# Two attentions and two feed-forward layers: one block for the projections with the first maxima, one block for the dense layers in between

## What was changed

The semaphores are cleared by five engines instead of one. The tables and the projections become one block of 16 units (512 rows and half of the heads each); variants that are never read for a chunk are zeroed once instead of computed; the bf16 middle part is made by ACT and the low part by POOL. The first pair's parts are loaded within the block, its 128 maxima tiles run beside units 5 to 15, and the next pair's first 26 follow them. In the last pair DVE does the two steps of the diagonal units straight from PSUM, in place of ACT's copy and POOL's two operations. The three dense stages become one block, written out without loops; there, residuals are added by PE through an identity matmul, PSUM is read by ACT, both norms are applied by ACT, and PE, ACT and DVE do the output projection 8 tiles ahead of the feed-forward. The feed-forward's up result has one buffer in PSUM (three banks) instead of two.

```diff
-                for n, sem in mine.items():      # all by pool
+    def clear(eng, share):
+        for n, sem in flat[share::5]:
...
+def parts_of(u):
+    chunk = u % QB
+    return [KEY] + ([LEFT] if chunk else []) + ([RIGHT] if chunk < QB - 1 else []) + [RAW]
+def tiles_behind(u, step):
+    many = (GROUPS - WITH_TILES) * STEPS          # 16, 5, 8
+    n = (u - WITH_TILES) * STEPS + step
+    return range(TILES * n // many, TILES * (n + 1) // many) if u >= WITH_TILES else range(0)
...
 stage_prologue, sync
+                for u in range(GROUPS):
+                    sp.wait_ge(s["low"], up_to(parts_upto(u + 1)))
+                    sp.wait_ge(s[f"out{u % 2}"], up_to(64 * (u // 2)))
+                    for i in range(4):
+                        sp.dma_start(dst.rearrange("v e d t -> d (v e) t"), ...)
...
+                    if u == QB:
+                        sp.wait_ge(s["out1"], up_to(64 * 2))
+                        load_p1(sp, Pair(0, 0))
+                    if u == QB + 3:
+                        load_p2(sp, Pair(0, 0))
+                    if u == QB + 5:
+                        load_p1(sp, Pair(0, 1))
...
 stage_prologue, tensor
+                    if u == WITH_TILES:
+                        pe.wait_ge(sa["p1load0"], up_to(192))
+                    for step in range(STEPS):
+                        if step < TPC and u % (2 * QB) >= QB:
+                            values(u, step)
+                        if step in (TPC, TPC + 1) and u + 1 < GROUPS:
+                            project(u + 1, step - TPC)
+                        for n in tiles_behind(u, step):
+                            tile(n, 0, n)
...
 stage_prologue, pool and vector
+                def low(u):
+                    for i, var in enumerate(parts_of(u)):
+                        pool.wait_ge(s["mid"], up_to(parts_upto(u) + i + 1))
+                        pool.tensor_tensor(part[:, u % QB, var, 2, :], full[:, u % FULLS, var, :], part[:, u % QB, var, 1, :], ALU.subtract)
...
+                    for step in range(STEPS):
+                        if step < len(parts_of(u)):
+                            split(u, step)
+                        if step >= TPC and u % (2 * QB) >= QB:
+                            values(u, step - TPC)
+                        for n in tiles_behind(u, step):
+                            tile(n, 0, n)
...
 stage_attention, vector
+                        elif kind == "score" and not nxt and s_unit(n)[2]:
+                            dve.tensor_tensor(tb[:, k % DIAGS], ps_s[:, n % 2], toep[...], ALU.mult).then_inc(s["copied"], 1)
+                            dve.tensor_tensor(tb[:, k % DIAGS], tb[:, k % DIAGS], mb[...], ALU.add).then_inc(s["less"], 1)
...
 stage_dense, tensor
+                def up(i):
+                    pe.wait_ge(s["h"], up_to(i))
+                    pe.wait_ge(s["xsev"], up_to(2 * (c + 1)))
...
+                for i in range(NT):
+                    c, t = divmod(i, TPC)
+                    if t == TPC - 1 and c + 1 < CHUNKS:
+                        turn_rows(c + 1, min(NT, i + FAR))
+                    if i + FAR < NT:
+                        turn_heads(i + FAR, turned)
+                    if t < TPC - 1 and i + 1 < NT:
+                        up(i + 1)
+                    if i:
+                        turn_hidden(i - 1)
+                    if i + FAR < NT:
+                        out_rows(i + FAR, turned)
+                    if t == TPC - 1 and i + 1 < NT:
+                        up(i + 1)
+                    if i:
+                        down(i - 1)
...
 stage_dense, vector
+                for i in range(NT):
+                    dve.wait_ge(s["silu"], up_to(i + 1))
+                    dve.tensor_tensor(h[:], sg[:, i % 2], ps_u[:, F:2 * F], ALU.mult).then_inc(s["h"], 1)
...
+                    for k in range(QS):
+                        quantize_hidden(i, k)
...
+                    if c + 1 < CHUNKS:
+                        for k in range(*QSTEPS[t]):
+                            quantize_rows(c + 1, k)
```

More of the change, by code:

```diff
@@ L64, in open_sems @@
     s = {stage: {n: ctx.enter_context(nc.semaphore(stage + n)) for n in names.split()} for stage, names in SEMS.items()}
+    flat = [(n, sem) for mine in s.values() for n, sem in mine.items()]
+    def clear(eng, share):
+        for n, sem in flat[share::5]:
+            eng.sem_clear(sem)
+            if n not in FROM_ZERO:
+                eng.sem_inc(sem, 1)
     with nc.Block() as block:
@@ L67, in _ @@
         def _(pool):
-            for mine in s.values():
-                for n, sem in mine.items():
-                    pool.sem_clear(sem)
-                    if n not in FROM_ZERO:
-                        pool.sem_inc(sem, 1)
+            clear(pool, 0)
+        @block.vector
+        def _(dve):
+            clear(dve, 1)
+        @block.scalar
+        def _(act):
+            clear(act, 2)
+        @block.tensor
+        def _(pe):
+            clear(pe, 3)
+        @block.sync
+        def _(sp):
+            clear(sp, 4)
     return {stage: dict(mine, passed=s["all_"]["passed"]) for stage, mine in s.items()}
@@ L78, in up_to @@
     return n + 1
[L81 to L167, removed]
@@ L468, in ring_use, with place, parts_upto, scaled_upto @@
     return out
-def stage_attention(nc, g, a):
+GROUPS = 2 * B * QB
+FULLS = 3
+WITH_TILES = 5
+STEPS = 8
+PBANKS = 2
+def place(u):
+    return u // (2 * QB), u // QB % 2, u % QB
+def parts_of(u):
+    chunk = u % QB
+    return [KEY] + ([LEFT] if chunk else []) + ([RIGHT] if chunk < QB - 1 else []) + [RAW]
+def parts_upto(u):
+    return sum(len(parts_of(n)) for n in range(u))
+def scaled_upto(u):
+    return parts_upto(u) - 2 * u
+def tiles_behind(u, step):
+    many = (GROUPS - WITH_TILES) * STEPS
+    n = (u - WITH_TILES) * STEPS + step
+    return range(TILES * n // many, TILES * (n + 1) // many) if u >= WITH_TILES else range(0)
@@ new lines, in pair_loads, with load, load_p1, load_p2 @@
+def pair_loads(g, s, p1, p2):
+    def load(sp, dst, var, into, j, sem):
+        for r, n in RUNS:
+            first = 0 if var == KEY else Q_PARTS[r]
+            for hh in range(2):
+                src = g["scr"][j.c:j.c + 1, var, first:first + (n if var == KEY else 1),
+                               hh * HD:(hh + 1) * HD].rearrange("a e d t -> (a e) d t")
+                if var != KEY and n > 1:
+                    src = src.broadcast_to([n, HD, T])
+                sp.dma_start(dst[HD * r:HD * (r + n), hh, into, :], src).then_inc(sem, 16)
+    def load_p1(sp, j):
+        for into, var in enumerate((RAW, KEY)):
+            load(sp, p1[j.par], var, into, j, s[f"p1load{j.par}"])
+    def load_p2(sp, j):
+        for hh in range(2):
+            for r, part in enumerate(Q_PARTS):
+                src = g["scr"][j.c:j.c + 1, RAW:RIGHT + 1, part, hh * HD:(hh + 1) * HD, :]
+                sp.dma_start(p2[j.par][HD * r:HD * r + HD, hh, RAW:RIGHT + 1, :],
+                             src.rearrange("a v d t -> d (a v) t")).then_inc(s[f"p2load{j.par}"], 16)
+        load(sp, p2[j.par], KEY, KEY, j, s[f"p2load{j.par}"])
+    return load_p1, load_p2
@@ new lines, in store_maxima, with load_maxima @@
+def store_maxima(sp, g, s, mt, mparts):
+    for r, n in RUNS:
+        part = mparts[:, Q_PARTS[r], :].unsqueeze(1).broadcast_to([2 * TB, n, P])
+        sp.dma_start(g["m6"][r:r + n].rearrange("r a p -> a r p"), part).then_inc(s["mstore"], 16)
+    sp.dma_start(g["mrow"], mt[:]).then_inc(s["mstore"], 16)
+def load_maxima(sp, g, s, buf, sem):
+    for qb in range(QB):
+        cols = slice(qb * CH, (qb + 1) * CH)
+        src = g["m6"].rearrange("r (h t) p -> r h (t p)", h=2)[:, :, cols]
+        for var in (LEFT, RIGHT):
+            sp.dma_start(buf[ROWS + qb:ROWS + AUG:QB, :, var, cols], src).then_inc(s[sem], 16)
@@ L581, in body @@
                     if this is None:
-                        load_p1(nxt)
-                        load_p1(nxt.plus(1))
-                        load_p2(nxt)
-                        load_v(nxt)
-                        turned_max(nxt, slot_of("first", "turn", None) + 1)
+                        load_rows(nxt)
+                        for hh in range(2):
+                            sp.dma_start(p2[1][ROWS:ROWS + AUG, hh, KEY, :],
+                                         g["w6"].rearrange("r q t -> (r q) t")).then_inc(s["waug"], 16)
+                        sp.wait_ge(s["setup"], up_to(2))
                         return
@@ L642, in body @@
                             qb, kb, diag = s_unit(n)
+                            if n == 0 and this.c == 1:
+                                pe.wait_ge(s["waug"], up_to(64))
                             if n == 0:
@@ L774, in body @@
                             mine = place_in(EXP_ORDER, n, SCORE_ORDER)
-                            if SCORE_ORDER[(mine - 1) % TB] == "d":
+                            if SCORE_ORDER[(mine - 1) % TB] == "d" and nxt:
                                 k = diag_count(mine - 1)
```

(208 more changed lines are left out.)

1037 lines of the change are left out of this document (494 added, 543 removed).

## What the kernel has to compute

```python
# x: (2, 2048, 256), 16 heads of 16
def _L0_attn_ref(x, Wq, bq, Wk, bk, Wv, bv, Wo, bo, alpha):
    q, k, v = heads(x @ Wq.T + bq), heads(x @ Wk.T + bk), heads(x @ Wv.T + bv)
    scores = jnp.einsum('bqhd,bkhd->bhqk', q, k) * scale
    scores = scores * jnp.exp(-alpha * lag)          # lag = |i - j|
    out = einsum('bhqk,bkhd->bqhd', softmax(scores), v)
    return out @ Wo.T + bo
def _L0_ffn_ref(x, w_gate, w_up, w_down):            # 256 -> 704 -> 256
    # fp4_linear: both operands quantized in blocks of 16 along the last dim
    h = jax.nn.silu(fp4_linear(x, w_gate)) * fp4_linear(x, w_up)
    return fp4_linear(h, w_down)
x = _layernorm(x + _L0_attn_ref(x, ...))
x = _layernorm(x + _L0_ffn_ref(x, ...))
x = _layernorm(x + _L1_attn_ref(x, ...))             # linear attention
x = _layernorm(x + _L1_ffn_ref(x, ...))              # 8 experts, top 2
```

## Where the time went without the edit

| | us |
|---|---|
| median of 3 runs | 3683.9 (3662.7 to 3696.17) |
| profiled execution, its own time | 3656.15 |
| its span in the profile | 3654.5 |
| tables, projections and loads of the first pair, about | 0 to 275 |
| maxima tiles alone, about | 275 to 375 |
| the last pair without tiles beside it, about | 1785 to 1887 |
| feed-forward weights, about | 1887 to 1960 |
| output projection, about | 1960 to 2125 |
| feed-forward, about | 2125 to 2462 |

### Its profile

The page is one execution under the profiler, slowest core; times in us unless marked ns, Lnnn a source line. Parts: engine busy times, 40 slices in busy tenths (PEclk is TensorE's granted clock), DMA queues, the critical chain, the costliest instruction groups (busy, mean ns, idle before and its releaser), DMA issues. The chain is left out here.

```text
span 3654.5 us, 67295 instructions
## 1 busy us (share of the span) xinstructions
PE 3093.8 (85%) x22820; PEld 1725.1 (47%) x22821; DVE 2528.3 (69%) x6769; ACT 1738.5 (48%) x2072; POOL 1445.1 (40%) x745
## 2 busy tenths in 40 slices
PE   3619999999999999999953378887999996999997
PEld 1301333333333333333313244444666665999995
DVE  5739999999999999999516767773555554333334
ACT  2300788888888888888861112221222222211112
POOL 2320677877777878777850000000001102111110
PEclk8855999999999999999986689998999997999998
DMA  2852333333443333333013100003000003555555
GB/s 77 225 148 55 83 86 86 87 87 86 87 86 85 84 85 81 84 84 84 31 27 62 34 18 18 11 0 108 13 13 18 20 13 119 186 177 184 179 181 184
DMA packets 197622, 308.68 MB, mean 84 GB/s; under 512 B 86224, under 2 KB 142384, under 8 KB 195184
## 3 DMA queue, kind: packets, MB, share of 16 engines
q1 hardware_dynamic: 188576, 282.09, 29.6%
q0 software_dynamic: 7632, 22.16, 1.7%
q10 hardware_dynamic: 1152, 1.05, 0.1%
HBM read 238.91 MB, written 62.13 MB: 82 GB/s over the span
## 5 line engine op out<-in xcount | busy, mean ns | idle before, releaser
L702 DVE CUSTOM_DVE_ANT_0 ps_r<-ps_r,toep 128x512 f32<-128x512 f32 x2048 | 1353.0, 717 | 129.3 <-PE ps_r L635 89.2
L791 ACT ACTIVATE prob<-ps_s,csc 128x1024 f32<-128x1024 f32 x768 | 831.1, 1120 | 142.3 <-PE ps_s L657 120.6
L635 PE MATMUL ps_r<-p 96*128 96x512 bf16 x2048 | 740.5, 400 | 89.0 <-DMA p<-scr_scratch 74.8
L749 POOL TENSOR_TENSOR tb<-tb,toep 128x1024 f32<-128x1024 f32 x256 | 606.6, 2369 | 407.6 <-ACT tb L781 369.4
L657 PE MATMUL ps_s<-p 120*128 120x512 bf16 (+1 forms) x2048 | 610.7, 380 | 32.7 <-ACT tb L781 25.7
L752 POOL TENSOR_TENSOR tb<-tb,mb 128x1024 f32<-128x1024 f32 x256 | 605.7, 2366 | 20.1
L673 PE MATMUL ps_o<-prob,vp 128*32 128x256 f32 x8192 | 548.2, 385 | 1.9 <-ACT prob L788 1.5
L635 PEld LDWEIGHTS ps_r<-p 96*128 96x128 bf16 x2048 | 197.6, 97 | 562.6 <-DVE mp L702 341.5
L781 ACT ACTIVATE tb<-ps_s 128x1024 f32<-128x1024 f32 x256 | 263.7, 1030 | 174.7 <-PE ps_s L657 173.3
L673 PEld LDWEIGHTS ps_o<-prob,vp 128*32 128x32 f32 x8192 | 213.6, 109 | 270.2 <-issue 177.8
L657 PEld LDWEIGHTS ps_s<-p 120*128 120x128 bf16 (+1 forms) x2048 | 189.3, 98 | 244.6 <-ACT tb L781 63.8
(11 more groups left out here) (304 smaller groups left out, 3263.0 us busy)
## 6 DMA issues: line engine op xcount, KB each, us to landing
moe_w<-in_W_dram SPq DMA_DIRECT2D x79, 1024.0 KB, 11.8
p<-scr_scratch SPq DMA_DIRECT2D x288, 192.0 KB
mb<-mrow_scratch SPq DMA_DIRECT2D x16, 2048.0 KB, 8.3
scr_scratch<-part SPq DMA_DIRECT2D x64, 384.0 KB, 6.0
p<-scr_scratch SPq DMA_DIRECT2D x96, 128.0 KB
moe_pt<-slots_scratch SPq DMA_DIRECT2D x72, 132.0 KB, 2.1
vscr_scratch<-vsb SPq DMA_DIRECT2D x2, 4096.0 KB, 15.9
vp<-vscr_scratch SPq DMA_DIRECT2D x16, 512.0 KB, 22.9
```

The costliest lines, as they stand in the source:

```text
L635: pe.matmul(ps_r[:, bank, :], buf[:, hh, 0, qt * P:(qt + 1) * P], buf[:, hh, 1, kc * CH:(kc + 1) * CH], start=True, stop=True)\
L702: dve.tensor_tensor_reduce(ps_r[:, bank, :], ps_r[:, bank, :], toep[:, col:col + CH], 1.0, -3.0e38, ALU.mult, ALU.max, mp[:, whose.par, hh ...
L749: pool.tensor_tensor(tb[:, k % DIAGS], tb[:, k % DIAGS], toep[:, col:col + CH].unsqueeze(1) .broadcast_to([P, 2, CH]), ALU.mult).then_inc( ...
L791: act.activation(prob[:, n % RING], ps_s[:, mine % 2], ACT.Exp, scale=csc[:, qb * TB + kb:qb * TB + kb + 1]).then_inc(s["exp"], 1)
```

## Measured

Change in run time: -6.3%.

The changed kernel takes 3448.96 us, median of 4 runs (3444.56 to 3450.77); the kernel before, beside it, 3680.22 us, median of 4 (3662.7 to 3696.17). The ratio is 0.9371 with a 95% interval from 0.9326 to 0.9415: 231 us faster.

The account below looks back on a forecast made before the run. It took DMA and a half-speed PE clock to limit the prologue, ACT the last pair before the change, and summed PE work per tile for the dense layers: 3684 - 145 - 15 - 124 = 3400 us, range 3325 to 3490.

Parts of the forecast that it names:

- The projections and first maxima together: Prologue: maxima tiles start at the sixth of 16 units, sharing PE with projections and values with little idling; 145 us saved.
- first scores at 235 us: Prologue: the first pair's scores begin at 235 us, where they began near 380 us before.
- roughly 160 us: Prologue: DVE's work, roughly 160 us, above POOL's 117 us of multiplications or subtractions.
- The forecast's limits for the prologue: Prologue: DMA, already 0.8 busy, and a half-speed PE clock limit the gain; no separate size given.
- The last pair, 15 us forecast: Last pair's tail: bound by ACT, 18.76 of 20 us; without 16 copies of about 1 us it gives 15 us.
- The dense layers, 120 to 125 us forecast: Middle between the attentions: three blocks, about 575 us, become about 455 us, so 120 to 125 us saved.
- 12.3 us a tile: Dense layers: PE's work per tile, 9.5 us for up, down and turning plus 2.8; DVE has about 10.3.
- The start was set at 55 us: Dense layers: the weights and two first chunks add 55 us.
- the loop, set at 391 for 32 tiles with its waits: Dense layers: 24 tiles of 12.3 us and 8 of 10.1 are 376 us; waits add 15.
- The way to the other side: Dense layers: one up buffer puts steps in series, 21 us a tile, 162 us lost; slower by over 1%: chance 0.02.
- Its other condition: Prologue, within the slower case: write traffic holds the gain to 100 us, so the kernel takes 3731 us.

## Review

### Why the forecast of 3400 us was 49 us low

The kernel got 231 us faster because two rows of blocks that followed one another became one block each. By the traces, the single block for the dense layers brings them from 598.3 to 476.8 us (121.5; 113.1 against a second trace of the kernel before), and the block of the projections with the first pair's maxima brings the first score from 377.7 to 285.1 us (92.6); the last pair gives 8.6. With the dense block alone the dense layers took 477.0 us, with the projection block alone the first score came at 284.8: each holds without the other.

Not all of this is work side by side. The first projection matmul starts at 15.6 us instead of 41.2: the first load is issued at 6.0 us instead of 17.9, behind the clearing of the semaphores, and the weights are loaded at the start of the block instead of at 33.6 us. So 25.6 of the 92.6 us come ahead of the projections, and 67.0 behind their start. And in the dense layers DVE's busy time fell from 416.9 to 350.5 us, as residuals and norms went to PE and ACT. No run separates this from the overlap.

- **The projections and first maxima together, 145 us forecast, 92.6 measured.** This is the step that failed: first scores at 235 us, with the maxima tiles from unit 5 sharing PE with little idling. PE stood 57.8 us before the first tile, waiting for the first pair's parts, and in order behind it ACT, POOL and DVE stood up to 48 us; from 80 to 100 us no engine was busy at all while DMA was at 0.28. The forecast had no term for the round trip through DRAM, as if working beside it were enough; the place in PE's order where the first tile stands is a part of it. The parts' 20 stores occupied SyncE from 39.4 to 74.4 us, the 12 loads were issued from 76.3 to 91.3, and PE went on at 104.9. With the tiles begun at unit 8 instead of 5, PE's wait was 11.6 us, the first score came at 270.9 us, and the kernel took 3432.5 us instead of 3449.0. Much of the rest of that hole had become a wait for the values' store, in the same queue behind those loads. With the hole made smaller the first score was still 36 us behind the forecast. Two things of it are seen: PE waited 40.3 us in all for DVE's reductions of the maxima tiles (42.8 with the tiles begun at unit 8), and DVE, put at roughly 160 us, was busy for 178 of the changed kernel's first 285. How much time each of them costs isn't shown. The Trainium skill, in "DMA: Bandwidth & Descriptors", section Issuing engines are not separate DMA queues, says that issuing from several engines saves only the sequencer's time, usually small beside the transfer; here the issue of those 20 stores took 28 of the 35 us, 1.64 us for one in the median of all 64 stores beside 6.9 us from issue to landing, so it isn't small in this trace.
- **The forecast's limits for the prologue, DMA and the half-speed clock.** DMA was named and was part of it (0.93 from 60 to 80 us). The clock fell to 0.50 through the wait, stood at 1.00 from 120 to 140 us, and was between 0.51 and 0.91 from 140 to 280, where DMA was at 0.41 to 1.05. What either cost there isn't shown.
- **The last pair, 15 us forecast, 8.6 measured.** ACT was the bound and the copies left it, as forecast. But 8.9 us of the freed time came back as ACT waiting for scores, with two score buffers. With the 16 diagonal units put back on ACT and POOL the stretch was 104.7 us again, but the kernel took 3444.8 us, no longer than with the change: the saving is seen in the stretch, and not in the whole time.
- **The dense layers, 120 to 125 us forecast, 121.5 measured.** The number came out (113.1 against the second trace of before); its reason did only in part. The forecast summed PE at 12.3 us a tile and took PE as the bound; product to product it was 11.6 us on average (360.4 us for 31 distances). With the two residual matmuls dropped, 41.2 us of PE work, the block took 480.7 us, no less. A part of that is the clock, lower in that trace. But at full clock in both, a round of four tiles took 46.4 us without them and 47.0 with them, for 3.2 us less of PE's time. So PE's sum isn't what sets a round: DVE almost without a gap fills one of its four distances, PE without a gap another, and in the other two both have gaps of 1 us and more. The start was set at 55 us and took longer, 78 us from the last pair's end to the first product (1788.5 to 1866.5); the loop, set at 391 for 32 tiles with its waits, took 360 for 31 distances, about 372 for 32. The two errors nearly offset each other, which is luck.
- **The way to the other side, one up buffer in series, 21 us a tile.** It didn't happen; PE waited 7.1 us in all for the product that frees the buffer. Its other condition, a prologue gain held to 100 us, did: the gain was 92.6.
- **The sum.** 145 + 15 + 124 = 284 forecast, 92.6 + 8.6 + 121.5 = 223 in the touched stretches, 231 in the medians. The difference between the last two is no larger than what the untouched linear attention varies by: two executions of the kernel before took 590.6 and 618.6 us there.

### What to carry to other kernels

When data goes to DRAM and comes back, overlapping the stages is not enough: see where the first consumer stands in the order of its engine, and put work that doesn't need the data ahead of it, enough for stores, issue and landing (here some 60 us). Stores, loads and buffer releases that share one issuing queue stand behind each other: with the hole made smaller, a store of values held DVE for 29.5 us. And the sum of an engine's work that agrees with a measured period isn't yet its cause: take some of that work away and look, and compare where the granted clock is the same. Cut two traces at the same events before comparing medians, and take a second trace where a kernel's times scatter.

### What the runs showed of the hardware that was not expected

- The same code at the same busy share ran at different granted clocks in two executions: the linear attention took 590.6 us at 0.92 to 0.98 of full speed over most of it, and 618.6 at 0.81 to 0.91. The times of the kernel of before follow it: 3646 us at a mean of 0.923, 3698 at 0.904. The changed kernel ran within 3444.6 to 3450.8 us. Why one execution gets the lower clock stays open.
- With less work on PE the clock was lower, in one trace: without the two residual matmuls the dense block ran at 0.83 to 0.91 in several windows, where it had run at 0.96 to 1.00, and its remaining up and down matmuls took 14 us longer. That the missing work is the cause isn't shown, as executions of the same code differ too. The Trainium skill, in "TensorE: Matmul & The Clock Gate", section What's actually happening, has the throttled state as the default from which activity releases the clock. The traces agree after idle time (0.50 in the hole from 60 to 100 us). They also show maxima tiles alone, before the change, at 0.50 from 300 to 320 us with PE busy for 18.73 of the 20 us.
- An issue on SyncE took 1.64 us in the median for the 64 stores of 384 KB in the kernel after (0.30 at least, 12.7 at most). The first two after a pause of 4 us and more took 0.30 to 0.47 us, most of those right behind them 1.2 to 2.3. That full queues hold the issuing engine is a reading of this, and not shown.
- In the prologue after, DVE's subtractions of 128x512 took 1046 ns in the mean with a median of 712 and a longest of 6816; before, 720 in the mean. POOL now has subtractions of its own beside them. What stretches the few long ones wasn't tried.
